# A two-layer transformer on eight cores: casts from the twelfth tile, two weight loads in the preceding stage, GpSimd's expert-stage order changed

## The chip, the cores and the metric

The kernel runs on the 8 cores of one Trainium2 chip. Each core computes one batch element by itself (2048 tokens of 1024 features); the cores exchange nothing. The metric is the device time of the slowest core, in microseconds (us).

## The reference, cut to what matters

```python
x = x + attn0(layernorm(x))        # 16 heads of 64, rotary positions, biases
x = x + moe(layernorm(x))          # 16 experts + a shared expert
x = x + attn1(layernorm(x))        # 16 heads, no rotary positions
x = x + ffn(layernorm(x))          # 4096 hidden, weights alpha * sign(w)

def moe(h):                        # h: 2048 x 1024 of one batch element
    scores = softmax(h @ gate_w.T)              # 2048 x 16
    w, idx = top_k(scores.T, 256)               # each expert takes 256 tokens
    for e in range(16):
        t = h[idx[e]]
        out[idx[e]] += ((gelu(t @ Wg[e].T) * (t @ Wu[e].T)) @ Wd[e].T) * w[e]
    return out + (gelu(h @ Ws_g.T) * (h @ Ws_u.T)) @ Ws_d.T   # 2048 hidden
```

The inputs are float32. The kernel computes the matrix products on bfloat16 copies, and weights are turned into bfloat16 by the DMA that loads them.

## The kernel before, in words

Each engine runs one program, written out by hand, that waits on semaphores; there is no scheduler. GpSimd (POOL) issues the DMAs that convert float32 to bfloat16, that gather or that add into DRAM, all on its one queue (q0, software_dynamic); SyncE (SP) issues the plain ones on q1. An engine issues in program order, so a GpSimd instruction that waits holds back all DMAs behind it. One buffer of 204 KB a partition, the arena, is laid out anew for each stage by `layout`.

The stages, in the order of the program for layer 0, then the same for layer 1 with the last one exchanged:

*Values and projections, then attention* (`ab_pe`, `ab_act`, `ab_dve`, `ab_gp`, `ab_sp`). Sixteen tiles of 128 tokens are loaded (`xr`, a ring of four, by SP, L637), their statistics taken (`a_stats`, L393), normalised (`a_normalise`, L404), transposed on TensorE (L257) and multiplied by the values' weights `wv` (L268). `wv` comes in two halves (L592), with the bias row `bvr` (L595). VectorE takes the statistics of tile c + 1 before it normalises tile c. From tile 3 on, query and key projections (L283) run beside, in 64 units of eight matmuls; for layer 0 each is rotated (L290, L435, L560). A pair of heads has eight units; its weights `wqk` (two buffers, L536) are issued by GpSimd at the end of the eight units two pairs ahead. Attention has 512 steps, 64 for a pair of heads: two score matmuls (L307), one exponential on ScalarE (L385), two value matmuls (L318). One unit of projections runs beside eight steps, twelve steps and a pair ahead of its use, so that the units end at step 435.

In layer 0 GpSimd also issues the casts: 64 DMAs (`cast`, L581) that turn `wd` in DRAM into `wdc`, bfloat16 in DRAM, 1 MB written each. Eight go out at tiles 3, 5, 7, 9, 11, 13, 14 and 15 (`EARLY_CASTS`), the others one a unit from unit 5, left out at each tenth unit; 60 in this stage. The output projection's `wo` goes on the same queue after unit 14. In layer 1, GpSimd turns the last layer's weights into signs there (`sign`).

*Output projection* (`c_pe` and so on). Sixteen tiles: matmuls with `wo` (L768), the residual `cr`, statistics, normalising (L839), transposes (L780) and, in layer 0, the gate's logits (L793, L799). Layer 0's normalised tiles are stored to DRAM as `xlnd` by GpSimd (L745); the experts gather from there. Between those stores GpSimd issues the first half of the shared expert's weights, two quarters of three loads each: at tiles 3, 6, 9 and 12, 13, 14 (L747 to L757). At the end VectorE waits for all stores before it clears `scw` (L868), which lies where their sources were.

*Experts* (`m_pe`, `m_act`, `m_dve`, `m_gp`, `m_sp`), layer 0 only. The work is 32 groups in `ORDER`: eight shared groups of 256 tokens over the first half of the shared hidden units (`a`), then 16 expert groups (`e`) with eight shared groups over the second half (`b`) between them, the last `b` at the end. An `e` group has 16 steps, the others 8; 384 steps in all, the eight `a` groups being steps 0 to 63. A step is 16 matmuls for gate and up (L967), a GELU (L1053), a product (L1113) and four matmuls down (L983). A finished group is copied out of PSUM (L1043, L1046, L1067, L1069) and added into `xres` in DRAM by GpSimd (`m_add`, L1144 for experts by index, L1150 for shared groups); each add waits until the one before has landed. VectorE runs the top-k of the gate scores in the steps 6 to 54, two operations a step, and forms `idx` at step 54. GpSimd then gathers the first two experts' tokens (L1158); TensorE transposes expert 0's in steps 58 and 61 (L994).

Weights: gate and up come as 120 loads of 1 MB into a ring of six slots (`load`, L1168), each of which waits until its slot's last user is through. `wdc` comes through a ring of three (`wh`) on SP's queue, and so do eight up chunks of experts 14 and 15 (`LATE`), which GpSimd first casts to `wuc` in DRAM (L1173), along with the last four chunks of `wd`. These twelve are issued in pairs: one pair ahead of group 0's add, one behind each of the adds of groups 0 to 4. The shared expert's second half, six loads (L1177), goes out after the adds of groups 6 and 7 (`m_gp`).

Into layer 1: GpSimd issues the last expert's scatter, then `wv`, `bvr` and `wqk`, and the last shared group's add at tile 0. VectorE takes the statistics of tiles 0 and 1 and normalises tile 0 (`a_first`, L1131) before it copies the last group out; TensorE waits for that copy before the first transposes. SP's first x load waits until the last expert's scatter has landed (L636).

## Time and profile before

| | us |
|---|---|
| median of three runs | 3715.79 |
| lowest, highest run | 3627.29, 3771.05 |
| the profiled execution | 3607.55 |
| its span on the slowest core, core 5 | 3605.9 |
| spans of the eight cores | 3582.4 to 3605.9 |
| TensorE busy (matmul) | 3072.3 |
| VectorE, ScalarE, GpSimd busy | 1464.7, 1545.3, 949.8 |
| bytes moved by DMA | 526.98 MB, mean 146 GB/s |

The stages on core 5: values and first attention to about 768 us, output projection to 881, experts to 2313, second attention to about 3053, and the rest to the end. Times are from the start of the span. In the timeline a row gives start, length, engine, line, operation, output<-input and count, and in square brackets the idle time of the engine before it and what ended that. `arena` stands for any tile in the arena, `ps` for PSUM.

### The profile page before, as it was taken

What the parts mean: (1) busy time and instruction counts of PE and PEld (TensorE: products, weight loads), DVE (VectorE), ACT (ScalarE), POOL (GpSimd) and SP (SyncE); (2) the same over time, 40 slices, a digit from 0 to 9 for tenths busy, and PEclk for the clock granted to TensorE, in tenths of its full rate; (3) what the DMA queues carried; (4) which work ended last, traced back from release to release, by engine and by line L of the source; (5) the groups of instructions that cost most, each with busy time, mean ns of one, the idle gap of its engine ahead of it and who ended that gap; (6) DMA issues with size and microseconds to landing.
All of it is one profiled execution on the core that took longest, in us unless ns stands there. A gap on an engine that the chain in (4) does not pass through costs nothing.

```text
span 3605.9 us, 53000 instructions; the slowest of 8 cores (3582.4 to 3605.9 us)
## 1 busy us (share of the span) xinstructions
PE 3072.3 (85%) x18214; PEld 1604.9 (45%) x18214; DVE 1464.7 (41%) x1995; ACT 1545.3 (43%) x1837; POOL 949.8 (26%) x844
## 2 busy tenths in 40 slices
PE   5899999988975888888577768799999998899998
PEld 2322222235643666666444445442222222466665
DVE  3476677654870112111111111246677777601011
ACT  2488888962210111111001101138888887233332
POOL 2333333224011111111111111136555554511010
PEclk8999999999997899999788888899999999999999
DMA  9999876439997999999999998625444445931010
GB/s 165 118 123 117 106 106 106 82 96 234 146 120 142 199 195 201 190 193 199 199 200 197 203 202 202 167 82 160 144 132 149 138 136 144 278 129 48 24 48 24
DMA packets 107902, 526.98 MB, mean 146 GB/s; under 512 B 13824, under 2 KB 14208, under 8 KB 78464
## 3 DMA queue, kind: packets, MB, share of 16 engines
q0 software_dynamic: 40352, 277.96, 50.4%
q1 hardware_dynamic: 67296, 245.63, 21.0%
q8 instruction: 160, 2.62, 0.3%
q14 instruction: 94, 0.77, 0.1%
HBM read 675.65 MB, written 155.19 MB: 230 GB/s over the span
## 4 chain that ended last, share of the span: by engine, by line
PE 55%; DMA 27%; DVE 6%; DVEq 4%; issue 3%; ACT 2%; POOL 2%; another core or an unknown queue 1%; SPq 0%; ACTq 0%; POOLq 0%
DMA arena<-wu 16%; PE ps L318 11%; PE ps L967 9%; PE ps L1258 6%; PE ps L307 6%; PE ps L1244 6%; PE ps L283 5%; PE ps L983 4%; DMA xres<-arena 4%; PE ps L268 2%; ACT arena L385 2%; DMA arena<-x 2%; PE ps L768 2%; DVEq L472 2%; DMA arena<-wuc 2%
## 5 line engine op out<-in xcount | busy, mean ns | idle before, releaser
L385 ACT ACTIVATE arena<-ps,mneg 128x1024 bf16<-128x1024 f32 x1024 | 1093.7, 1118 | 147.3 <-PE ps L307 145.0
L967 PE MATMUL ps<-arena 128*128 128x256 bf16 x6144 | 789.1, 284 | 277.1 <-DMA arena<-wu 156.4
L967 PEld LDWEIGHTS ps<-arena 128*128 128x128 bf16 x6144 | 620.1, 102 | 468.8 <-issue 314.4
L1053 ACT ACTIVATE arena<-ps 128x256 bf16<-128x256 f32 x384 | 147.2, 383 | 1223.7 <-PE ps L967 1219.1
L318 PE MATMUL ps<-arena 128*128 128x512 bf16 x2048 | 604.9, 388 | 58.0 <-DVE arena L468 57.1
L1113 DVE TENSOR_TENSOR arena<-arena,ps 128x256 bf16<-128x256 bf16 x384 | 160.2, 418 | 1052.2 <-ACT arena L1053 1044.9
L307 PE MATMUL ps<-arena 64*128 64x512 bf16 x2048 | 402.0, 388 | 31.6 <-ACT arena L385 24.6
L983 PE MATMUL ps<-arena 128*128 128x512 bf16 x1536 | 415.8, 399 | 12.9 <-DVE arena L1113 9.7
L283 PE MATMUL ps<-arena 128*128 128x512 bf16 x1024 | 375.1, 382 | 5.9 <-DVE nm L441 5.9
L307 PEld LDWEIGHTS ps<-arena 64*128 64x128 bf16 x2048 | 103.1, 93 | 458.5 <-issue 458.5
L550 POOL TENSOR_TENSOR arena<-arena 128x512 bf16<-128x512 bf16 x128 | 136.9, 1069 | 575.0 <-DVE arena L425 352.7
L1282 ACT ACTIVATE arena<-ps,b1c,a 128x256 bf16<-128x256 f32 x256 | 144.2, 564 | 309.3 <-PE ps L1244 309.3
L1258 PE MATMUL ps<-arena 128*128 128x512 bf16 x1024 | 262.0, 380 | 9.3 <-DVE arena L1291 3.9
L1244 PE MATMUL ps<-arena 128*128 128x256 bf16 x2048 | 266.2, 274 | 1.4 <-ACT arena L889 1.4
L318 PEld LDWEIGHTS ps<-arena 128*128 128x128 bf16 x2048 | 128.8, 98 | 299.3 <-issue 271.2
L587 POOL TENSOR_SCALAR arena<-arena 128x1024 bf16<-128x1024 f32 x64 | 232.9, 3640 | 28.3 <-DMA w2s<-arena 23.4
L1244 PEld LDWEIGHTS ps<-arena 128*128 128x128 bf16 x2048 | 201.5, 98 | 78.6 <-issue 2.2
L477 DVE RECIPROCAL arena<-arena 128x512 f32<-128x512 f32 x64 | 214.6, 3353 | 5.2
L983 PEld LDWEIGHTS ps<-arena 128*128 128x128 bf16 x1536 | 153.0, 102 | 140.1 <-issue 39.8
L1168 POOL DMA_DIRECT2D arena<-wg x64 | 42.6, 693 | 652.7 <-PE ps L967 623.1
L1291 DVE TENSOR_TENSOR arena<-ps,arena 128x1024 f32<-128x1024 f32 x16 | 18.8, 1218 | 427.2 <-PE ps L1258 427.2
L441 DVE TENSOR_REDUCE nm<-ps 128x1 f32<-128x512 f32 x128 | 88.5, 691 | 242.7 <-PE ps L297 241.1
(143 smaller groups left out, 2611.0 us busy)
## 6 DMA issues: line engine op xcount, KB each, us to landing
wdc<-wd POOLq DMA_DIRECT2D x64, 1024.0 KB, 18.8
arena<-wdc SPq DMA_DIRECT2D x64, 1024.0 KB
arena<-wg POOLq DMA_DIRECT2D x64, 1024.0 KB, 37.7
arena<-wu POOLq DMA_DIRECT2D x56, 1024.0 KB, 43.0
arena<-x SPq DMA_DIRECT2D x32, 512.0 KB, 8.4
xres<-arena POOLq DMA_DIRECT2D x32, 512.0 KB
arena<-xres SPq DMA_DIRECT2D x32, 512.0 KB, 7.7
arena<-w1t SPq DMA_DIRECT2D x32, 512.0 KB, 4.2
```

The costliest lines, as they stand in the source:

```text
L283: mm = t.matmul(bank(k, 6 + un % 2), k.wqk[p % 2][:, i, ts(u % 2)], k.xln[:, i, ts(u // 2, 512)], start=(i == 0), stop=(i == DC - 1))
L307: mm = t.matmul(bank(k, 2 * (n % 2) + h), k.kk[p % 2][ts(h, 64), ts(it % 16)], k.q[p % 2][ts(h, 64), ts(it // 16, 512)], start=True, stop= ...
L318: mm = t.matmul(bank(k, 4 + h), k.v[kc][:, p * 192 + h * 64:p * 192 + h * 64 + 128], k.p[n % 6][:, ts(h, 512)], start=(kc == 0), stop=(kc ...
L385: s.activation(k.p[n % 6], bank(k, 2 * (n % 2), 2), AF.Exp, bias=k.mneg[p % 2][:], scale=0.125).then_inc(k.ex, 1)
L477: v.reciprocal(k.den, k.den)
L587: g.tensor_scalar(k.sgo[j % 2], k.sgi[j % 2], 3e38, 1.0, ALU.mult, ALU.min).then_inc(k.sg_p, 1)
L967: mm = t.matmul(bank(k, n % 3)[:, ts(kind, 256)], w[:, ts((fs % 4) * 8 + i)], x, start=(i == 0), stop=(i == DC - 1))
L983: mm = t.matmul(bank(k, 4 + 2 * t2 + h), k.hh[n % 4][:, ts(t2)], w[:, (fs % 4) * 1024 + h * 512:(fs % 4) * 1024 + (h + 1) * 512], start=(f ...
L1053: s.activation(k.hh[n % 4], bank(k, n % 3)[:, 0:256], AF.Gelu).then_inc(k.gl, 1)
L1113: v.tensor_tensor(h, h, bank(k, n % 3)[:, 256:512], ALU.mult).then_inc(k.hv, 1)
L1244: mm = t.matmul(bank(k, n % 3)[:, 0:256], k.s1[:, j, ts(i)], k.xln[:, i, ts(g, 256)], start=(i == 0), stop=(i == DC - 1))
L1258: mm = t.matmul(bank(k, 4 + 2 * t2 + h), k.fh[n % 4][:, ts(t2)], k.s2[j][:, ts(h, 512)], start=(j == 0), stop=(j == NJ - 1))
```

## The change

The casts start at tile 11, go on each tile to 15 and then at every unit from 5 to 63, so that all 64 are issued in the first attention. `wv` gets a function of its own, `values_weights`; for layer 1 it is called in the expert stage, in front of the last expert's add, after all up steps of expert 14. The shared expert's loads get one too, `m_shared`: the first quarter is issued behind unit 63 of the first attention, the second at tiles 4, 7 and 10 of the output projection. In the expert stage the casts to `wuc` are eight, in pairs behind the adds of groups 0 to 3; the second half's shared loads go out in two threes, each ahead of one of the adds of groups 6 and 7. `a_first` normalises tile 0 before the statistics of tile 1; in the second layer the last group's copy stands between the two halves of tile 0. Buffers move in the arena so that these loads have room.

```diff
-    k.xr = [V((80 + 4 * i) * KB, D, F32) for i in range(4)]
-    k.wv = [V(off * KB, DC * 512).rearrange("p (i d) -> p i d", i=DC) for off in (188, 102)]
+    k.xr = [V((88 + 4 * i) * KB, D, F32) for i in range(4)]
+    k.wv = [V(off * KB, DC * 512).rearrange("p (i d) -> p i d", i=DC) for off in (192, 80)]
...
-    k.wsg = [V((112 + 8 * i) * KB, 4096) for i in range(2)]
-    k.wsu = [V((128 + 8 * i) * KB, 4096) for i in range(2)]
-    k.wsd = [V((144 + 8 * i) * KB, 4096) for i in range(2)]
-    k.slot = [V((160 + 8 * i) * KB, 4096) for i in range(5)] + [V(80 * KB, 4096)]
+    k.wsg = [V(off * KB, 4096) for off in (176, 120)]
+    k.wsu = [V(off * KB, 4096) for off in (152, 136)]
+    k.wsd = [V(off * KB, 4096) for off in (144, 112)]
+    k.slot = [V(off * KB, 4096) for off in (192, 80, 160, 168, 128, 184)]
...
     a_stats(k, v, l, 0)
+    a_normalise(k, v, l, 0)
     a_stats(k, v, l, 1)
-    a_normalise(k, v, l, 0)
...
-EARLY_CASTS = [3, 5, 7, 9, 11, 13, 14, 15]
+def values_weights(k, g, l):
+    for h in range(2):
+        g.dma_start(out=k.wv[h], in_=k.dram[f"wv{l}"][h].rearrange("p (i d) -> p i d", i=DC)).then_inc(
+            k.wv_ld[h], 16)
+        if h == 0:
+            g.dma_start(out=k.bvr, in_=k.dram[f"bv{l}"]).then_inc(k.bv_ld, 16)
+
+
+EARLY_CASTS = [11, 12, 13, 14, 15]
...
         g.wait_ge(k.xr_ld[1], 16)
-    for h in range(2):
-        g.dma_start(out=k.wv[h], in_=k.dram[f"wv{l}"][h].rearrange("p (i d) -> p i d", i=DC)).then_inc(
-            k.wv_ld[h], 16)
-        if h == 0:
-            g.dma_start(out=k.bvr, in_=k.dram[f"bv{l}"]).then_inc(k.bv_ld, 16)
+        values_weights(k, g, l)
     weights(0)
...
             unit(un)
-        if l == 0 and un % 10 < 9 and un < NU - 1:
-            cast(len(EARLY_CASTS) + un - 5 - un // 10)
+        if l == 0 and un < NU:
+            cast(len(EARLY_CASTS) + un - 5)
         if un < NU and un % 8 == 7:
...
             sign(un - 8)
+        if l == 0 and un == NU - 1:
+            g.wait_ge(k.rp_q, NU)
+            for kind in range(3):
+                m_shared(k, g, 0, 0, kind)
...
             g.dma_start(out=k.xlnd[ts(c), :], in_=k.xn[c % 2]).then_inc(k.xn_st[c % 2], 16)
-            if c == 3:
-                g.dma_start(out=k.wsg[0], in_=k.dram["wsg"][0]).then_inc(k.sh_ld[0], 16)
-            if c == 6:
-                g.dma_start(out=k.wsu[0], in_=k.dram["wsu"][0]).then_inc(k.sh_ld[0], 16)
-            if c == 9:
-                g.dma_start(out=k.wsd[0], in_=k.dram["wsd"][0]).then_inc(k.sh_ld[0], 16)
-            if c == 12:
-                g.dma_start(out=k.wsg[1], in_=k.dram["wsg"][1]).then_inc(k.sh_ld[1], 16)
-            if c == 13:
-                g.dma_start(out=k.wsu[1], in_=k.dram["wsu"][1]).then_inc(k.sh_ld[1], 16)
-            if c == 14:
-                g.dma_start(out=k.wsd[1], in_=k.dram["wsd"][1]).then_inc(k.sh_ld[1], 16)
+            if c in (4, 7, 10):
+                m_shared(k, g, 0, 1, (c - 4) // 3)
...
-LATE = [(ex, q, 1) for ex in (14, 15) for q in range(4)] + [(15, q, 2) for q in range(4)]
+LATE = [(ex, q, 1) for ex in (14, 15) for q in range(4)]
 CAST = [(ex, q, kind) for ex in range(E) for q in range(4) for kind in range(2) if (ex, q, kind) not in LATE]
...
             evac(g - 1)
-    a_first(k, v, 1)
+    a_stats(k, v, 1, 0)
     evac(NG - 1)
+    a_normalise(k, v, 1, 0)
+    a_stats(k, v, 1, 1)
...
+def m_shared(k, g, half, q, kind):
+    dst, src = ((k.wsg, "wsg"), (k.wsu, "wsu"), (k.wsd, "wsd"))[kind]
+    g.dma_start(out=dst[q], in_=k.dram[src][2 * half + q]).then_inc(k.sh_ld[q], 16)
+
+
 def m_gp(k, g):
...
         ex, q, kind = LATE[i]
-        dst = k.wuc[i] if kind == 1 else k.wdc[ex * 4 + q]
-        g.dma_start(out=dst, in_=k.dram[("wg", "wu", "wd")[kind]][ex, q]).then_inc(k.wl_cv, 16)
-
-    def shared(half, q, kind):
-        dst, src = ((k.wsg, "wsg"), (k.wsu, "wsu"), (k.wsd, "wsd"))[kind]
-        g.dma_start(out=dst[q], in_=k.dram[src][2 * half + q]).then_inc(k.sh_ld[q], 16)
+        g.dma_start(out=k.wuc[i], in_=k.dram["wu"][ex, q]).then_inc(k.wl_cv, 16)
 
     g.wait_ge(k.c_lgt, TC)
     for c in range(NSLOT):
         load(c)
-    late(0)
-    late(1)
     for gr in range(6):
         m_add(k, g, gr)
-        if 2 * gr + 3 < len(LATE):
-            late(2 * gr + 2)
-            late(2 * gr + 3)
+        if 2 * gr + 1 < len(LATE):
+            late(2 * gr)
+            late(2 * gr + 1)
     for i in range(2):
         g.wait_ge(k.xn_st[i], 16 * 8)
     g.wait_ge(k.tk_ev, 1)
     gather(0)
     gather(1)
-    m_add(k, g, 6)
-    m_add(k, g, 7)
     for q in range(2):
         g.wait_ge(k.dn_mm, 56 + 4 * (q + 1))
         for kind in range(3):
-            shared(1, q, kind)
+            m_shared(k, g, 1, q, kind)
+        m_add(k, g, 6 + q)
     for ex in range(E):
...
                 m_add(k, g, group_of("e", ex - 1))
+    g.wait_ge(k.up_mm, BASE[group_of("e", E - 2)] + 16)
+    values_weights(k, g, 1)
     m_add(k, g, group_of("e", E - 1))
 
 
 def m_sp(k, s):
     s.wait_ge(k.c_tr, TC)
     s.dma_start(out=k.anti, in_=k.dram["anti"]).then_inc(k.anti_ld, 16)
-    s.wait_ge(k.wd_cv, 16 * (4 * E - 4))
+    s.wait_ge(k.wd_cv, 16 * 4 * E)
     for c in range(len(HALF)):
```

## Rows read from the trace of the kernel before

**Rows 1.** Windows by stage: us, busy time and count by engine, granted clock, DMA share, GB/s.
```profile
200.00:300.00 100.00, 93.64 (x432) 27.95 (x431) 71.46 (x79) 87.58 (x82) 32.30 (x35) 1.00 0.99 120
...
950.00:960.00 10.00, 9.27 (x66) 6.12 (x67) 9.50 (x15) 1.44 (x4) 0.00 (x0) 1.00 0.92 125
...
1110.00:1120.00 10.00, 10.00 (x82) 7.81 (x81) 1.68 (x4) 3.36 (x6) 0.44 (x1) 1.00 0.01 2
...
1200.00:1400.00 200.00, 185.06 (x1391) 136.18 (x1389) 39.20 (x79) 32.09 (x73) 32.69 (x38) 0.95 1.02 198
```

**Rows 2.** Tile x: the times from issue to landing of its 32 loads.
```profile
DMA to landing us min/median/max: 3.2/8.4/36.4
```

**Rows 3.** Timeline, TensorE, first layer: the two long stops and eight value matmuls further on.
```profile
76.33 1.01 PE L257 MATMUL ps<-identb,arena 128*128 128x128 bf16 x8 [16.10 <-DVE arena L404]
...
77.14 3.62 PE L268 MATMUL ps<-arena 128*128 128x512 bf16 x8
...
84.83 1.89 PE L268 MATMUL ps<-arena 128*128 128x512 bf16 x8
...
123.92 1.01 PE L257 MATMUL ps<-identb,arena 128*128 128x128 bf16 x8 [4.42 <-DVE arena L404]
```

**Rows 4.** Tile wd: its casts, duration of one issue, first and last start.
```profile
L581 POOL DMA_DIRECT2D wdc<-wd x60: 516/547/605, 20.9 to 682.0; - x60
...
L1173 POOL DMA_DIRECT2D wdc<-wd x4: 1162/1174/1183, 1020.1 to 1046.8; - x4
```

**Rows 5.** Timeline, VectorE and then TensorE, at the start of the expert stage.
```profile
893.80 0.91 DVE L868 MEMSET arena<- 48x1024 f32 x1 [9.88 <-DMA xlnd<-arena]
...
895.42 3.57 PE L967 MATMUL ps<-arena 128*128 128x256 bf16 x16 [8.31 <-DVE arena L1113]
```

**Rows 6.** Timeline, TensorE and GpSimd by turns: idx, a group's add, the gather, its use.
```profile
1061.42 1.87 PE L983 MATMUL ps<-arena 128*128 128x512 bf16 x4 [2.97 <-DVE idx L1105]
...
1072.23 1.81 POOL L1150 DMA_DIRECT2D xres<-arena  x2 [24.24 <-DMA xres<-arena]
...
1074.32 1.10 POOL L1158 DMA_INDIRECT arena<-xlnd,idx  x1 [0.27 <-issue]
...
1095.45 1.01 PE L994 MATMUL ps<-identb,arena 128*128 128x128 bf16 x8 [22.16 <-DMA arena<-xlnd,idx]
```

**Rows 7.** Timeline: step 62, the add of group 7, the fourth quarter of expert 0.
```profile
1106.34 1.91 PE L967 MATMUL ps<-arena 128*128 128x256 bf16 x16
...
1119.56 1.74 POOL L1150 DMA_DIRECT2D xres<-arena  x2 [23.45 <-ACT arena L1046]
...
1180.35 1.87 PE L967 MATMUL ps<-arena 128*128 128x256 bf16 x8 [37.31 <-DMA arena<-wg]
...
1186.93 1.86 PE L967 MATMUL ps<-arena 128*128 128x256 bf16 x8 [4.72 <-DMA arena<-wu]
```

**Rows 8.** Timeline, TensorE and then VectorE, from the experts into the second attention.
```profile
2310.62 2.75 PE L983 MATMUL ps<-arena 128*128 128x512 bf16 x12
...
2329.68 1.01 PE L257 MATMUL ps<-identb,arena 128*128 128x128 bf16 x8 [16.31 <-DVE arena L1069]
...
2334.85 3.06 PE L268 MATMUL ps<-arena 128*128 128x512 bf16 x8
...
2319.28 1.29 DVE L393 BATCH_NORM_STATS2 stt<-arena 128x6 f32<-128x512 f32 x2 [7.44 <-DMA arena<-xres]
...
2328.21 1.22 DVE L1069 COPY arena<-ps 128x1024 f32<-128x1024 f32 x1
```

**Rows 9.** Waits of TensorE: us in total, times, longest.
```profile
PE ps L967 <- DMA arena<-wuc: 20.6, 6, 8.3
```

**Rows 10.** Cores: span and clock; the waits of core 4's TensorE for normalised tiles.
```profile
core 4: 3600.0 us, clock 0.938
...
PE ps L257 <- DVE arena L404: 34.0, 3, 16.4
```

**Rows 11.** DMA issues in 200 to 300 us: count, KB each, median us to landing.
```profile
wdc<-wd POOLq DMA_DIRECT2D x9, 1024.0 KB, 25.8
```

More of the change, by code:

```diff
@@ L158, in layout @@
     k.xln = V(0, DC * T).rearrange("p (i t) -> p i t", i=DC)
-    k.xr = [V((80 + 4 * i) * KB, D, F32) for i in range(4)]
-    k.xh = [V((96 + 2 * i) * KB, D) for i in range(2)]
-    k.bvr = V(100 * KB, D, BF16, 1)
-    k.wv = [V(off * KB, DC * 512).rearrange("p (i d) -> p i d", i=DC) for off in (188, 102)]
+    k.xr = [V((88 + 4 * i) * KB, D, F32) for i in range(4)]
+    k.xh = [V((104 + 2 * i) * KB, D) for i in range(2)]
+    k.bvr = V(202 * KB, D, BF16, 1)
+    k.wv = [V(off * KB, DC * 512).rearrange("p (i d) -> p i d", i=DC) for off in (192, 80)]
     k.v = [V(32 * KB + c * 3 * KB, NP * 192) for c in range(TC)]
@@ L175, in layout @@
     k.sq = [V((164 + i) * KB, 512) for i in range(4)]
-    k.wqk = [V((172 + 4 * i) * KB, 2048).rearrange("p (i c) -> p i c", i=DC) for i in range(2)]
-    k.cos, k.sin = V(180 * KB, T), V(184 * KB, T)
+    k.wqk = [V(off * KB, 2048).rearrange("p (i c) -> p i c", i=DC) for off in (172, 184)]
+    k.cos, k.sin = V(176 * KB, T), V(180 * KB, T)
     k.nat = [V((144 + 4 * i) * KB, D, F32) for i in range(2)]
     k.sgo = [V((156 + 2 * i) * KB, D) for i in range(2)]
-    k.sgi = [V((180 + 4 * i) * KB, D, F32) for i in range(2)]
+    k.sgi = [V((176 + 4 * i) * KB, D, F32) for i in range(2)]
     k.wo = V(188 * KB, DC * D).rearrange("p (i d) -> p i d", i=DC)
-    k.cr = [V(off * KB, D, F32) for off in (172, 176, 32, 36)]
+    k.cr = [V(off * KB, D, F32) for off in (172, 184, 32, 36)]
     k.x1 = [V((48 + 4 * i) * KB, D, F32) for i in range(3)]
@@ L208, in layout @@
     k.s2p = [V(off * KB, n * D).rearrange("p (j c) -> p j c", j=n)
-             for off, n in ((180, 4), (40, 4), (32, 4), (48, 4), (56, 6), (76, 8), (102, 2))]
+             for off, n in ((176, 4), (40, 4), (32, 4), (48, 4), (56, 6), (76, 8), (102, 2))]
     k.s2 = [part[:, j, :] for part in k.s2p for j in range(part.shape[1])]
```

## The prediction

> **What bounds the kernel now.** I read the windows by stage first, then in each stage the engine timelines for the wait that ends last. In the first attention the 16 DMA engines are occupied (share 0.99 in 200 to 300 us) by the casts of `wd`, but TensorE and ScalarE set the pace: 82 exponentials in 100 us, 1.22 us a step. In the expert stage DMA is the bound: from 1200 to 1400 the share is 1.02 at 198 GB/s and TensorE waits for weights. Two stretches inside that stage differ: around 950 VectorE is busy 9.50 of 10 us (the top-k), and from 1110 to 1120 the DMA engines stand idle (share 0.01), just before the stretch that they bound [rows 1]. So bytes taken off a DMA queue count only where a wait for them shows; I looked for those waits.
>
> There are five. (1) First layer, normalising and values: an x tile lands after up to 36.4 us, the shortest after 3.2 [rows 2]; TensorE stands still for 16.10 us, later for 4.42, and its next eight matmuls take 3.62 us where eight take 1.89 further on [rows 3]. Casts of `wd` are in the queue from 20.9 us on [rows 4]. (2) At the start of the expert stage VectorE waits 9.88 us for stores of `xlnd`, which lie behind three shared-weight loads on GpSimd's queue, and TensorE 8.31 [rows 5]. (3) TensorE waits 22.16 us for the first expert's gather; GpSimd issues it at 1074.32, though TensorE shows `idx` done at 1061.42, because it stood 24.24 us in a group's add [rows 6]. (4) The fourth quarter of expert 0 waits 37.31 us for its gate and 4.72 for its up weights [rows 7]. (5) Into the second attention TensorE stands 16.31 us, VectorE 7.44 before that for an x tile [rows 8].
>
> **The change part by part** (profiled execution: 3607.55 us, span 3605.9, the core is 5).
>
> *Casts from tile 11.* The casts at tiles 3, 5, 7 and 9 go; 11 to 15 now have five instead of four, and every later unit one. At tile 8 only `wv`, `wqk`, cos and sin are left beside x, and they have landed by then. The 16.10 us and the slow matmuls behind them (3.62 - 1.89 = 1.7) go: 17.8. The second stop is 4.42 + 1.7 = 6.1; there five casts now lie beside x tiles 14 and 15, but no backlog from before. Bounds: it goes wholly, or stays; I leave 1.5 of it, nearer to the low end because the casts at 5, 7 and 9 no longer lie ahead. Core 5: 17.8 + 6.1 - 1.5 = 22.4 us. The new order of the first two tiles makes stats 1 start about 3 us later; TensorE waits for `wv` then, which hides it. The later casts cost nothing as long as attention sets the pace (below, third rival). Sixty-four casts now end in attention where 60 did.
>
> *Shared weights earlier.* Three loads move to unit 63 of attention, where the queue has only casts; three to tiles 4, 7 and 10, so that none is in front of the last stores of `xlnd`. VectorE's 9.88 us go, TensorE's 8.31, and its next 16 matmuls take 1.91 us [rows 7] in place of 3.57 [rows 5]: 10.0 us. Below: nothing, if the stores are slow by themselves. I take 10, as nothing else stands ahead of them on that queue; next to come is VectorE's own fill of the scores.
>
> *GpSimd's order in the expert stage.* Eight casts follow the first four adds instead of twelve around six; the four casts of `wd` at 1020 to 1046 [rows 4] and with them the long adds are gone. The eight shared groups don't get shorter by that: VectorE's top-k paces them [rows 1]. The gather goes out when `idx` is there, 1061.4 in old time, 13 us earlier, onto a queue that has run dry. TensorE needs it at 1095.45 - 22.16 = 1073.3, 12 us later. A gather's landing on an idle queue isn't shown; its bounds are the shortest x tile's 3.2 us [rows 2] and this gather's 21 (1074.32 to 1095.45), so of the 22.16 between 0 and 9 stay; I leave none, nearer to the tile, as the casts are gone: 22 us.
>
> *Shared weights of the second half before the adds of groups 6 and 7.* Before, they were issued after the add at 1119.56, and the gate weights behind them let TensorE on at 1180.35 [rows 7]: 59 us for six loads, an add and the gate load, 8.4 MB, 7.1 us a MB. Now the first three need only step 62, which starts at 1106.34: 14.7 us earlier, in the idle stretch [rows 1]. Group 6's add, which ran in it, now lies between them: 1.05 MB, 7.4 us. So the wait shrinks by 7.3 to 14.7; I take 10. From there on DMA sets the pace to the end of the stage, so every microsecond that its start moves is kept.
>
> *Values' weights beside expert 15.* Two loads, 2.1 MB, move from behind the last scatter to the start of expert 15. Its `wuc` loads run on SP's queue; TensorE waits 20.6 us in all for `wuc`, six times [rows 9]. Added there: between 0 (they fit into gaps) and 2.1 x 7.1 = 15 us. I take 7, since only part of expert 15 waits for loads. The Trainium skill ("DMA: Bandwidth & Descriptors", "Issuing engines are not separate DMA queues") says that DMAs of different issuers interleave on the same 16 engines, which speaks against this move; the x tile's 36.4 us on SP's queue, with casts on GpSimd's, agrees. By the rule alone all 15 us would be paid, and the sum would be 8 us higher.
>
> *Into the second attention.* Without `wv` in the way x tile 0 lands within some 4 us; VectorE does stats 0, then copies the last group out before normalising 0 and stats 1. TensorE's last matmul ends at 2313.4 (2310.62 + 2.75). The first transposes follow VectorE's copy (1.22) and one normalising, the value matmuls the stats of two more tiles (1.29 each, near 1.9 with the small operations behind, an estimate), a normalising and eight transposes (1.01): about 2322 in place of 2334.85 [rows 8], 13 us. Bounds: 5 (x still late behind the scatter) to 16.31 + 3.
>
> *Sum on core 5:* -22.4 - 10 - 22 - 10 + 7 - 13 = -70.4, to 3535.5. Core 4 ends at 3600.0 and has only the long x stop (16.4 us its longest) [rows 10]; 16.4 + 1.7 - 1.5 = 16.6 there makes -64.6, to 3535.4. The slowest of eight will be a little later: 3538, and with 1.65 us around the span **3540 us**, 1.9% below the profiled execution. That execution lies 108 us under the median of the three runs shown, and 20 under the lowest of them.
>
> **The rivals.**
>
> *More is given back, 3505.* Expert 0's loads run at the 198 GB/s of the windows [rows 1], 5 us a MB: the wait of part (4) ends 20 to 28 us earlier than I reckon, and `wv` fits into gaps (7 more). For it: the steady rate. Against: the same loads took 7.1 us a MB.
>
> *Part is swallowed, 3575.* The gather still waits for a busy queue (10 to 20 us of the 22), x tile 15 stops TensorE for 6, `wv` costs 15. For it: each of these shows long landings now. Against: the queue is dry at 1110 even with twelve casts.
>
> *Slower, 3660: the casts outrun the queue in the first attention.* They now come every unit, 8 x 1.22 = 9.76 us, and `wqk` of the next pairs stands behind them on GpSimd's queue. It is issued nine units (88 us) before its use, the last time at unit 47, after 42 paced casts. With some 30 us queued from the start, TensorE loses 42 x (c - 9.76) + 30 - 88 us for a cast of c us; the gain of 67 is gone at c = 12.7, and at c = 14 the loss is 120, which gives 3660. For it: 25.8 us median landing in 200 to 300 [rows 11], so two or three are in flight. Against: nine landed in those 100 us together with `wo` and a `wqk`, so c is under 11.1. The Trainium skill ("HBM Reference", "Bandwidth") gives a core beside a busy neighbour some 358 GB/s; a cast reads 2.1 MB and writes 1.05, an estimate of 8.8 us by that page, under the pace.
>
> **How the numbers follow.** The forecast has 0.60, the first rival 0.20, the second 0.14, the third 0.04; 0.02 is for no effect (the loads are hidden anyway). 2%, about what a measurement of this kernel can tell from no change, is the line at 3535. The forecast lies 5 us above it with some 20 either way, so 0.27 of its 0.60 goes to faster: faster 0.27 + 0.20 = 0.47, same 0.33 + 0.14 + 0.02 = 0.49, slower 0.04. The forecast's own terms reach from 3495 (all low bounds) to 3575. The range starts there and ends at 3650, since a median can lie as far above a profiled execution as before's 108: 3540 + 108.
>
> **What would show it.** Right: TensorE has no stop near 60 us in the first layer; VectorE's fill of the scores follows its softmax at once; the gather goes out within 1 us of `idx`; the DMA share has no hole before the second shared half, and the wait in expert 0's fourth quarter is near 30 us; a little more waiting for `wuc` in expert 15; some 9 us from the expert stage's last matmul to the first value matmul. Wrong: a stop for `wqk` in the first attention, a gather that still takes 20 us, or an expert stage from step 80 to the last group that takes more than now.

## The result, and the profile after

The changed kernel is faster by 1.6%: a ratio of 0.9844 to the kernel before, with a 95% interval of 0.9802 to 0.9886. On the same chip its runs took 3567.74 and 3573.76 us against 3627.29 and 3627.35, some 57 us less; the forecast was 67 us (1.9%) below a profiled execution of 3607.55. The medians, 3625.1 of four runs against 3671.57, and the cores 0 to 3 of one variant below (wv_back), hold executions in which something slowed a whole die whatever the kernel was; those are left out of the ratio and of the reading.

The profiled execution took 3567.74 us; its cores span 3534.8 (core 5) to 3566.1 (core 6). I read it by the same stages. The table gives the mean of eight cores, worked out from the starts in each core's TensorE timeline; the last column is a second profile of the same kernel (after_again, below). Each profile is one execution.

| stage (mean of eight cores, us) | before | after | again |
|---|---|---|---|
| 6th to 7th value tile (the stop near 60 us) | 21.6 | 5.8 | 5.8 |
| 7th to 14th value tile | 43.3 | 50.2 | 49.9 |
| attention begins | 149.2 | 140.5 | 140.8 |
| attention; output projection | 612.3; 112.2 | 612.5; 111.7 | 612.9; 111.7 |
| expert stage, steps 0 to 4 | 18.5 | 9.6 | 9.6 |
| steps 55 to 60 (`idx`, gather) | 38.7 | 14.4 | 14.6 |
| steps 75 to 77 (expert 0, fourth quarter) | 48.6 | 40.1 | 41.8 |
| step 80 to expert 14 | 973.3 | 982.1 | 972.7 |
| expert 15 | 51.1 | 57.1 | 59.0 |
| last step to first value matmul of layer 1 | 24.5 | 14.0 | 13.8 |
| end | 3593.5 | 3550.8 | 3543.3 |

All six parts of the change show at their places, five at about the size forecast. The exception comes first. Timeline of the slowest core, 6, TensorE, then VectorE, then SP's issues; it answers to [rows 3]:

```profile
120.21 1.01 PE L257 MATMUL ps<-identb,arena 128*128 128x128 bf16 x8 [18.03 <-DVE arena L404]
121.02 2.98 PE L268 MATMUL ps<-arena 128*128 128x512 bf16 x8
124.25 1.90 PE L268 MATMUL ps<-arena 128*128 128x512 bf16 x8
...
117.32 1.29 DVE L393 BATCH_NORM_STATS2 stt<-arena 128x6 f32<-128x512 f32 x2 [19.71 <-DMA arena<-x]
...
83.40 0.33 SPq L645 DMA_DIRECT2D arena<-x  x1
```

The 16.10 us near 60 us are gone, but x tile 15, issued at 83.40, is there only when VectorE's wait for it ends, at 117.32: TensorE stands still for 18.03 us where before's second stop was 4.42 (on core 5; no other core of before has one there). Core 7, which has the same program, in the same views:

```profile
93.05 1.28 DVE L393 BATCH_NORM_STATS2 stt<-arena 128x6 f32<-128x512 f32 x2
...
78.92 0.33 SPq L645 DMA_DIRECT2D arena<-x  x1
```

The DMA issues around these two rows, core 6 and then core 7, give the time from issue to landing of that one tile:

```profile
arena<-x SPq DMA_DIRECT2D x1, 512.0 KB, 33.8
...
arena<-x SPq DMA_DIRECT2D x1, 512.0 KB, 5.8
```

So core 7 issues it 4.5 us earlier, has it 28 us sooner after the issue, and has no stop. Cores 0, 3, 4 and 6 are hit, one of each pair of neighbours 0/1, 2/3, 4/5, 6/7: in each the one that issues later (82.5 to 83.7, against 78.9 to 80.5). Against its own casts each core issues the tile alike (cores 6 and 7 both 0.3 us ahead of their second cast), so a core's own order does not decide it; what does is not shown. Attention then begins at 151.3 to 152.8 us on the hit cores and at 128.3 to 129.8 on the others. Of the 15.7 us won near 60 us, 6.9 are lost again here on the mean, and all of them on the hit cores, which are also the four that end last.

The rest of core 6's timeline, in this order: VectorE's fill of the scores and TensorE's entry into the experts [rows 5]; `idx`, gather and expert 0's transposes [rows 6]; the second shared half and expert 0's fourth quarter [rows 7]; the way into the second attention [rows 8]:

```profile
881.04 0.91 DVE L866 MEMSET arena<- 48x1024 f32 x1 [0.19 <-issue]
878.20 5.40 PE L965 MATMUL ps<-arena 128*128 128x256 bf16 x48 [0.24 <-issue]
...
1047.49 1.86 PE L981 MATMUL ps<-arena 128*128 128x512 bf16 x4 [2.97 <-DVE idx L1103]
1048.24 1.10 POOL L1163 DMA_INDIRECT arena<-xlnd,idx  x1 [21.20 <-DVE idx L1103]
1059.95 0.61 PE L992 MATMUL ps<-identb,arena 128*128 128x128 bf16 x8
...
1070.38 0.60 POOL L1155 DMA_DIRECT2D arena<-wsg  x1 [17.23 <-PE ps L981]
...
1072.06 1.89 POOL L1150 DMA_DIRECT2D xres<-arena  x2
1080.72 0.56 POOL L1155 DMA_DIRECT2D arena<-wsg  x1 [6.78 <-PE ps L981]
...
1136.78 1.86 PE L965 MATMUL ps<-arena 128*128 128x256 bf16 x8 [30.53 <-DMA arena<-wg]
1143.08 1.86 PE L965 MATMUL ps<-arena 128*128 128x256 bf16 x8 [4.44 <-DMA arena<-wu]
...
2283.47 2.75 PE L981 MATMUL ps<-arena 128*128 128x512 bf16 x12
2290.08 0.61 PE L257 MATMUL ps<-identb,arena 128*128 128x128 bf16 x8 [3.86 <-DVE arena L404]
2295.18 3.05 PE L268 MATMUL ps<-arena 128*128 128x512 bf16 x8
...
2286.17 1.29 DVE L393 BATCH_NORM_STATS2 stt<-arena 128x6 f32<-128x512 f32 x2 [1.48 <-DMA arena<-xres]
```

The fill follows with no wait (9.88 before). The gather goes out 0.75 us after TensorE shows `idx` done (12.9 before), and the transposes that had waited 22.16 us have no wait at all. The gather's two DMAs now land after 5.2 us in the median, where core 5 of before, in the same view, has 18.1:

```profile
arena<-xlnd,idx POOLq DMA_INDIRECT x2, 5.2
...
arena<-xlnd,idx POOLq DMA_INDIRECT x2, 18.1
```

The quarter waits 30.53 instead of 37.31. From TensorE's last matmul to the first value matmul it is 2295.18 - 2286.22 = 9.0 us, where it was 21.5. Core 6's windows by stage, TensorE's waits, and the DMA issues of 200 to 300 us, to set beside core 5's [rows 1, 9, 11]:

```profile
200.00:300.00 100.00, 93.64 (x433) 27.88 (x433) 71.55 (x76) 88.64 (x83) 30.48 (x33) 1.00 1.02 121
1060.00:1070.00 10.00, 10.00 (x87) 7.52 (x85) 2.83 (x6) 1.89 (x5) 0.00 (x0) 1.00 0.01 2
1200.00:1400.00 200.00, 168.31 (x1246) 122.77 (x1245) 34.76 (x71) 28.38 (x65) 27.35 (x35) 0.91 1.01 197
```

```profile
PE ps L965 <- DMA arena<-wuc: 26.2, 6, 9.2
```

```profile
wdc<-wd POOLq DMA_DIRECT2D x9, 1024.0 KB, 46.7
...
arena<-wqk POOLq DMA_DIRECT2D x1, 512.0 KB, 37.5
```

The expert stage is as DMA-bound as before (share 1.01, 197 GB/s). TensorE waits 5.6 us more for `wuc`; its timeline puts 9.4 of the 26.2 us into expert 15 (on core 5 of before 6.3 of 20.6), the rest into expert 14. On the mean of cores the wait in expert 15 is 10.4 us (5.9 before). A cast now takes 46.7 us to land in that window, not 25.8, and `wqk` 37.5; no core's TensorE waits for it yet. One hole stayed: from 1060 to 1070 the DMA engines are idle (share 0.01), between the gather and the shared loads.

### The profile page after: what moved, and what is told of

Its sections match the earlier page's. It is cut to its first block, busy times and chain, and to the rows that moved or that the text cites. A ratio compares the mean times of both kernels' runs of the same rounds, so it can differ in the third digit from the quotient of the medians.

```text
span 3566.1 us, 53002 instructions; the slowest of 8 cores (3534.8 to 3566.1 us)
## 1 busy us (share of the span) xinstructions
PE 3067.6 (86%) x18214; PEld 1603.8 (45%) x18214; DVE 1458.4 (41%) x1995; ACT 1545.5 (43%) x1837; POOL 949.2 (27%) x844
## 4 chain that ended last, share of the span: by engine, by line
PE 50%; DMA 30%; DVE 7%; DVEq 6%; issue 3%; ACT 2%; POOL 2%; another core or an unknown queue 0%; ACTq 0%; POOLq 0%; SPq 0%
PE ps L318 11%; DMA arena<-wu 9%; DMA xres<-arena 8%; PE ps L307 6%; PE ps L1257 6%; DMA xres<-arena,idx 6%; PE ps L1243 6%; PE ps L965 5%; PE ps L283 5%; PE ps L268 3%; PE ps L981 2%; ACT arena L385 2%; PE ps L766 2%; DMA arena<-wuc 2%; DVEq L472 2%
## 5 line engine op out<-in xcount | busy, mean ns | idle before, releaser
L307 PE MATMUL ps<-arena 64*128 64x512 bf16 x2048 | 403.3, 389 | 31.3 <-ACT arena L385 24.4
L981 PE MATMUL ps<-arena 128*128 128x512 bf16 x1536 | 415.9, 399 | 11.2 <-DVE arena L1111 7.7
L595 POOL TENSOR_SCALAR arena<-arena 128x1024 bf16<-128x1024 f32 x64 | 232.8, 3637 | 38.6 <-DMA w2s<-arena 33.8
## 6 DMA issues: line engine op xcount, KB each, us to landing
arena<-wdc SPq DMA_DIRECT2D x64, 1024.0 KB, 14.7
```

The source lines that it names most:

```text
L307: mm = t.matmul(bank(k, 2 * (n % 2) + h), k.kk[p % 2][ts(h, 64), ts(it % 16)], k.q[p % 2][ts(h, 64), ts(it // 16, 512)], start=True, stop= ...
L595: g.tensor_scalar(k.sgo[j % 2], k.sgi[j % 2], 3e38, 1.0, ALU.mult, ALU.min).then_inc(k.sg_p, 1)
L981: mm = t.matmul(bank(k, 4 + 2 * t2 + h), k.hh[n % 4][:, ts(t2)], w[:, (fs % 4) * 1024 + h * 512:(fs % 4) * 1024 + (h + 1) * 512], start=(f ...
```

## The experiments

There are two theories at first. One: the loss in the first stage is made by the casts at tiles 11 to 15, and the rest is as forecast. Its rival: the x loads are late by themselves, or the casts' lateness costs nothing at the end, since the expert stage waits for loads anyhow. The runs are from three chips, on which the kernel before took 3604.45 to 3608.74 us in the median; each ratio is to that kernel on the same chip. Where stages are compared, each variant is one profile, set beside after_again.

**casts_behind_x**: all five early casts behind the last x tile.

```diff
-        if l == 0 and c in EARLY_CASTS:
-            cast(EARLY_CASTS.index(c))
+        if l == 0 and c == TC - 1:
+            for i in range(len(EARLY_CASTS)):
+                cast(i)
```

> All five early casts are issued at tile 15, after x tile 15 has landed; everything else is the changed kernel. Theory: the casts at tiles 11 to 14 hold up x tile 15, so that cores 0, 3, 4 and 6 begin attention at 151 to 153 us and the others at 128 to 130. Then here no core stops at tile 15, all eight begin attention at 126 to 131 us, and the slowest core ends 12 to 22 us sooner than the changed kernel's 3566, near 3548. Rival: x tile 15 is late by itself, as cores that share memory load at once; then four cores still begin at about 152 and the end stays within 5 us of 3566.

Ratio 0.9865 (0.9828 to 0.9901), profiled at 3550.71. The stop is gone on all cores, attention begins at 130.8 us (128 to 133), and core 6's x tile 15 lands 3.4 us after its issue: so the casts make the stop, not the loads. But attention took 618.0 us where the changed kernel needs 612.5, the output projection 115.8 for 111.7, and the end is at 3543.0 on the mean. Core 6's issues of 200 to 300 us, and a wait of its TensorE from 140 to 760:

```profile
wdc<-wd POOLq DMA_DIRECT2D x11, 1024.0 KB, 70.2
arena<-wqk POOLq DMA_DIRECT2D x2, 512.0 KB, 63.0
```

```profile
PE ps L283 <- DMA arena<-wqk: 3.2, 2, 2.1
```

Five casts at once, sooner than before, put the queue 70 us behind, and `wqk` becomes late: 1.4 to 6.9 us of waiting on each of the eight cores, 4.1 on their mean. That is the third rival, in small. With the slower output projection it eats the 10 us by which attention begins sooner than in after_again, whose mean end is 3543.3.

**casts_62**: as that, the last two casts behind the add of group 4 in the expert stage, and `wv` of layer 1 only behind the 13th up step of expert 15.

```diff
...
-        if l == 0 and un < NU:
+        if l == 0 and un < NU - 2:
...
+        if gr == 4:
+            for i in (62, 63):
+                g.dma_start(out=k.wdc[i], in_=k.dram["wd"][i // 4, i % 4]).then_inc(k.wd_cv, 16)
...
```

> The changed kernel with four edits: the five early casts at tile 15; units 62 and 63 without a cast; the last two casts of wd behind group 4's add in the expert stage; the values' weights at step 13 of expert 15. Theory: the queue takes about 10 us a cast while all cores cast, so 64 of them with wqk and wo do not fit behind tile 15, and the kernel with five casts at tile 15 pays for it with late wqk and late first shared loads (attention 618 us and output projection 116, on the mean of cores, against 613 and 112). Two casts fewer take some 20 us off the backlog: median landing of a cast in 400 to 600 us about 55 in place of 73 to 76, attention 612 to 614, output projection 112 to 113, so that the 10 us from the first tiles are kept at the start of the expert stage (855 us on the mean of cores against 865), and the end is 3520 to 3535 on the mean. Rival: attention in step on all cores is slower by memory, whatever the backlog; then attention stays at 616 or more.

Ratio 0.9868 (0.9799 to 0.9936), an interval too wide to set it beside the others. The output projection is back at 111.4, so its 4 us in casts_behind_x came from the last two casts; moved, they cost nothing (steps 55 to 59 in 11.2 us). Casts still land after some 75 us and attention still takes 618.0, which I had not expected: leaving casts out at the end doesn't shorten a queue that is long from the start.

**three_casts**: as casts_62, with three casts at tile 15 in place of five, and the others one a unit.

```diff
...
-EARLY_CASTS = [11, 12, 13, 14, 15]
+EARLY_CASTS = [15, 15, 15]
...
```

> Three casts at tile 15, one at each unit from 5 to 63, the last two behind group 4's add; the values' weights at step 13 of expert 15; the rest is the changed kernel. The kernel with 62 casts left out the last two, and the median landing stayed at 75 us, since what piles up is there from tile 15 on. Theory: the clump of five is the pile; with three the landing in 200 to 600 us is 20 us shorter, near 55, wqk lands after 45 to 50 us, no wait for it is left, attention takes 612 to 614 us on the mean of cores (618 with five), and the start of the expert stage is 853 to 858. With expert 15 at 50 to 54 us the mean end is 3528 to 3536, some 10 us under the changed kernel's second trace (3543), and the ratio to the kernel before is 0.978 to 0.984. Rival: the lead at the start of the expert stage is eaten by the loads there, which go at the pace of memory that all cores share; then the mean end is that of the kernel with the later values' weights alone (3535) or more.

Ratio 0.9829 (0.9809 to 0.985), runs of 3537.57 to 3544.11. Attention begins at 131.3 (129 to 133) and takes 612.4; the mean end is 3529.2, the lowest of all variants. Core 6's issues of 200 to 300 us:

```profile
wdc<-wd POOLq DMA_DIRECT2D x11, 1024.0 KB, 51.5
arena<-wqk POOLq DMA_DIRECT2D x2, 512.0 KB, 44.4
```

At 44 us `wqk` is in time, and so it is at 51.0 (500 to 600 us): no core waits for it. At 63 it was not.

**casts_back**: the casts' old places at tiles 3, 5, 7, 9, 11, 13, 14 and 15, then one a unit to unit 60.

```diff
-EARLY_CASTS = [11, 12, 13, 14, 15]
+EARLY_CASTS = [3, 5, 7, 9, 11, 13, 14, 15]
...
-        if l == 0 and un < NU:
+        if l == 0 and un < NU - 3:
```

> Casts at tiles 3, 5, 7, 9, 11, 13, 14, 15 as before and at units 5 to 60, 64 in all; the rest is the changed kernel. Theory: the stop of 16 us near 60 us returns on all cores (fifth to sixth tile 21 to 23 us against 6), the two clusters go, attention begins at 145 to 157 us on all cores, and the backlog in attention is larger than before the change, 35 to 50 us of landing in 400 to 600 us against 9 to 14, as the pace is one cast a unit. On the slowest core this costs no more than 5 us against the changed kernel; on the mean 6 to 10.

```profile
76.54 1.01 PE L257 MATMUL ps<-identb,arena 128*128 128x128 bf16 x8 [15.70 <-DVE arena L404]
```

TensorE's timeline (core 5) has the old stop. Attention begins at 148.6 us (146 to 155, no two groups of cores), against 140.5 and 140.8 in the two profiles of the changed kernel. So the changed places are worth 8 us on the mean of the cores at the start of attention, not the 17 to 22 forecast. At the end, 3553.6, it is 2.8 us behind the one and 10.3 behind the other: what the end feels of the 8 is not settled by that.

**after_again**: the changed kernel once more, unaltered, beside the variants.

> The changed kernel once more. It tells how much of the 9 us that it loses from step 80 to expert 14 (982 us on the mean of cores against 973 before) belongs to the kernel and how much to the execution: 979 to 985 again if to the kernel, 970 to 976 if the first trace was a slow one. Theory of the two clusters: one core of each pair that shares memory (0 or 1, 2 or 3, 4 or 5, 6 or 7) again begins attention near 152 us and the other near 129.

3552.31. The stops come again, in part on other cores (2, 4 and 6; cores 0 and 1 share one: attention begins at 140.2 and 141.1 there), so the two groups are less regular than I expected. Step 80 to expert 14 took 972.7 us, as before's 973.3, and over the thirteen profiles of this case it took 970.3 to 974.5, but for the 982.1 of the changed kernel's first. So those 9 us don't belong to the kernel. They may belong to the chip of the first result: there the kernel before took 3627.29 and 3627.35, and 3596.00 to 3616.61 in the runs that are read beside these variants.

**wv_later** and **wv_later_timed**: `wv` of layer 1 behind the 13th up step of expert 15.

```diff
-    g.wait_ge(k.up_mm, BASE[group_of("e", E - 2)] + 16)
+    g.wait_ge(k.up_mm, BASE[group_of("e", E - 1)] + 13)
```

> The values' weights of layer 1 wait for step 13 of expert 15 in place of the end of expert 14's up steps. Theory: their 2.1 MB beside expert 15's loads are what makes expert 15 longer (57 us on the mean of cores against 51 before), while their absence behind the last scatter is what shortens the way into the second attention (15 us from the last step to the first value matmul, 25 before). Then expert 15 takes 50 to 53 us here and the way stays at 14 to 17 us: 4 to 7 us gained. Rival: expert 15 is longer because the whole stage runs behind on memory; then it stays at 56 to 58. A second rival: the later load runs into the x tiles, and the way goes back to 20 to 25 us.

> The changed kernel with the values' weights of layer 1 at step 13 of expert 15, timed. Theory: 4 to 8 us under the changed kernel, a ratio of 0.979 to 0.985 to the kernel before; expert 15 takes 50 to 54 us and the way into the second attention 14 to 17, as in its first trace. If the ratio is above 0.987, the 8 us of the first trace were the execution's.

3549.03 in the first; timed, a ratio of 0.983 (0.9807 to 0.9853). Core 1's waits in wv_later, then in after_again:

```profile
PE ps L965 <- DMA arena<-wuc: 20.5, 5, 7.4
...
PE ps L965 <- DMA arena<-wuc: 27.9, 6, 9.0
```

Expert 15 takes 51.7 and 51.9 us (59.0 in after_again), the way into layer 1, from the last step to the first value matmul, 14.6 and 13.6 (13.8): the cost of the early load goes, its gain stays.

**wv_back**: `wv` of layer 1 behind the last scatter, as before.

```diff
-    g.wait_ge(k.up_mm, BASE[group_of("e", E - 2)] + 16)
-    values_weights(k, g, 1)
     m_add(k, g, group_of("e", E - 1))
+    values_weights(k, g, 1)
```

> The values' weights of layer 1 again behind the last expert's scatter; the rest is the changed kernel. Theory: expert 15 takes 50 to 53 us (57 to 59 in the changed kernel, 51 before) and the way from the last step to the first value matmul is longer than the changed kernel's 15 but, with only one tile's statistics ahead of the last copy, shorter than 25: about 20 to 23. So it ends within 3 us of the changed kernel: the early load by itself gives nearly nothing. Rival: the 10 us of the way come from the copy's new place alone; then it is 15 to 17 here and the kernel gains 6.

Cores 4 to 7 alone are read: expert 15 in 51.3 us, the way into layer 1 in 21.6 on their mean, ends at 3546.4 where after_again's four end at 3540.9. Core 7's waits (in after_again 29.0 us in 5) and its way into layer 1:

```profile
PE ps L965 <- DMA arena<-wuc: 22.9, 6, 9.3
```

```profile
2254.76 2.75 PE L981 MATMUL ps<-arena 128*128 128x512 bf16 x12
2268.94 1.01 PE L257 MATMUL ps<-identb,arena 128*128 128x128 bf16 x8 [11.43 <-DVE arena L404]
```

So the move as made gives 7.8 us behind the experts (21.6 - 13.8) and takes 7.7 inside them (59.0 - 51.3): nearly nothing by itself. The 5.5 us at the end are one execution's and too few to settle its sign.

**adds_first**: the adds of groups 6 and 7 ahead of all six shared loads.

```diff
+    m_add(k, g, 6)
+    m_add(k, g, 7)
     for q in range(2):
...
-        m_add(k, g, 6 + q)
```

> The adds of groups 6 and 7 go back in front of the six shared loads of the second half; everything else is the changed kernel. Theory: the order alone brings expert 0's fourth quarter forward by 8 us on the mean of cores (from step 75 to step 77: 40 us in the changed kernel, 49 before), so here step 75 to 77 takes 46 to 50 us. If the loads set the pace from there to the end, the start of expert 14 is later by the same 6 to 10 us; if the stage has a rate of its own that eats the lead (the changed kernel loses 9 us of its lead between step 80 and expert 14), expert 14 starts no more than 3 us later.

Timeline of core 5, TensorE:

```profile
1139.41 1.87 PE L965 MATMUL ps<-arena 128*128 128x256 bf16 x8 [37.23 <-DMA arena<-wg]
```

The quarter waits 37.23 us again. Step 80 comes at 1146.9 on the mean, 6.1 later than in after_again, and expert 14 6.7 later. The lead is real, and the DMA-bound stage keeps it, as the nearly constant length from step 80 to expert 14 says too.

**late_back**: four casts of `wd` again in the expert stage, twelve late casts in the old order.

```diff
-        if l == 0 and un < NU:
+        if l == 0 and un < NU - 4:
...
-LATE = [(ex, q, 1) for ex in (14, 15) for q in range(4)]
+LATE = [(ex, q, 1) for ex in (14, 15) for q in range(4)] + [(15, q, 2) for q in range(4)]
...
+    late(0)
+    late(1)
     for gr in range(6):
         m_add(k, g, gr)
-        if 2 * gr + 1 < len(LATE):
-            late(2 * gr)
-            late(2 * gr + 1)
+        if 2 * gr + 3 < len(LATE):
+            late(2 * gr + 2)
+            late(2 * gr + 3)
```

> Twelve casts in the expert stage again, one pair ahead of group 0's add and one behind each of the adds of groups 0 to 4, and 60 in attention; the shared loads' place ahead of the adds of groups 6 and 7 stays. Theory: these casts alone delay the gather; TensorE stops for it again some 20 us (steps 55 to 59 take 32 to 35 us against 11 in the changed kernel and 34 before), and expert 0's fourth quarter waits less for it, since the loads go out no earlier than now relative to the steps: the start of expert 1 is 15 to 25 us later than the changed kernel's. Rival: the gather was held up by the adds' own order; then steps 55 to 59 stay below 20 us.

Timeline of core 2, GpSimd and TensorE:

```profile
1054.06 1.82 POOL L1150 DMA_DIRECT2D xres<-arena  x2 [16.54 <-DMA xres<-arena]
...
1056.18 1.09 POOL L1163 DMA_INDIRECT arena<-xlnd,idx  x1 [0.30 <-issue]
...
1071.11 1.01 PE L992 MATMUL ps<-identb,arena 128*128 128x128 bf16 x8 [13.12 <-DMA arena<-xlnd,idx]
```

Here the add stands in front of the gather again, and the transposes wait 13.12 us. So it is on cores 0, 2, 5 and 6, which enter the expert stage at 867 to 878 us. Cores 1, 3, 4 and 7 enter at 851 to 855, and there only the gather's landing is slow (13.9 to 19.9 us for the first of its two DMAs). Core 7, GpSimd and TensorE:

```profile
1024.76 1.09 POOL L1163 DMA_INDIRECT arena<-xlnd,idx  x1 [7.18 <-DVE idx L1103]
...
1041.97 1.01 PE L992 MATMUL ps<-identb,arena 128*128 128x128 bf16 x8 [4.64 <-DMA arena<-xlnd,idx]
```

On the mean steps 55 to 59 take 22.3 us (25.8 and 18.7 in the two groups), against 11.1 and before's 33.8: the twelve casts make half of the old stop, less than I expected. What the other half went with isn't shown. The second shared quarter's old place at the end of the output projection doesn't make it alone: with it, but with the eight casts, shared_back has 11.4 us here. The two together weren't tried. Of the 11.6 us by which step 80 is late, 11.0 are left at expert 14.

**shared_back**: the first shared half at tiles 3, 6, 9, 12, 13 and 14 of the output projection, as before.

```diff
-        if l == 0 and un == NU - 1:
-            g.wait_ge(k.rp_q, NU)
-            for kind in range(3):
-                m_shared(k, g, 0, 0, kind)
...
-            if c in (4, 7, 10):
-                m_shared(k, g, 0, 1, (c - 4) // 3)
+            if c in (3, 6, 9):
+                m_shared(k, g, 0, 0, (c - 3) // 3)
+            if c in (12, 13, 14):
+                m_shared(k, g, 0, 1, c - 12)
```

> The first half of the shared weights again at tiles 3, 6, 9, 12, 13 and 14 of the output projection; the rest is the changed kernel. Theory: VectorE waits again some 8 to 10 us for the stores of the normalised tiles, and the first four steps of the expert stage take 17 to 20 us on the mean of cores (9.6 in the changed kernel, 18.6 before); nothing else moves, so the expert stage from step 4 on is 7 to 10 us later than without. Rival: the stores are late because the six slots' loads follow them; then the steps stay at 10 to 12.

Timeline of core 3, VectorE and TensorE:

```profile
884.15 0.91 DVE L864 MEMSET arena<- 48x1024 f32 x1 [6.25 <-DMA xlnd<-arena]
...
885.77 3.57 PE L963 MATMUL ps<-arena 128*128 128x256 bf16 x16 [4.69 <-DVE arena L1109]
```

The fill waits for the stores again; steps 0 to 4 take 17.0 us for 9.6. An earlier start of this execution makes up 2.4 of the 7.4 us; of the other 5.0, 4.6 are left at step 80, 2.2 at expert 14, and none at the end (3542.6 against 3543.3). I had expected 7 to 10 from step 4 on. But a change of 2.4 us from step 80 to expert 14 is within what other profiles show there (970.3 to 974.5), and so small a rest at the end is one execution's: whether this lead is kept is open.

## Why the prediction was right and where it was wrong

*First tiles: the step that failed.* It was "I leave 1.5 of it, nearer to the low end because the casts at 5, 7 and 9 no longer lie ahead". The first half of that term held: the stop near 60 us went on all cores (21.6 to 5.8 us). But the casts beside x tiles 14 and 15 stop TensorE for 17.4 to 18.03 us on the four cores that are hit, above the bound of 6.1 that I had taken from before's second stop, and take some 7 us more than before on the mean. The row nearest to the new state was the first stop, 16.10 us: an x tile with casts ahead of it in the engines, the state that the change moves from x tile 8 to x tile 15. I took the smaller row because it stood at the same tile. casts_behind_x shows the cause (no cast beside x, no stop), casts_back the worth of the whole edit at the start of attention: 8 us, not 17 to 22. The second rival had the place ("x tile 15 stops TensorE for 6") and a third of the price.

*Later casts at no cost.* Held: attention 612.3 and 612.5. The third rival's mechanism is there all the same: on core 6 landings grow from 46.7 us (200 to 300) to 58.7 (500 to 600), so a cast takes a little over its pace of 9.76, about 10.1 (12 us more behind some 31 casts, an estimate), under the 12.7 at which that rival would have eaten the gain. The Trainium skill ("HBM Reference", "Specifications (TRN2)") gives each core of a pair some 358 GB/s, by which I had estimated 8.8 us; the rows say more.

*Shared weights earlier.* Forecast 10, measured 8.9, at the row named. Whether the end feels it is open (shared_back).

*GpSimd's order.* Forecast 22, measured 24: no wait for the gather is left, and its landing is near the low bound taken from the x tile (4.9 us for the first of its two DMAs). My reason, the casts and the long adds, makes half of it (late_back); the other half is not explained.

*Second shared half.* Forecast 10, bounds 7.3 to 14.7, measured 8.5 and 6.8, and adds_first shows the order to be the cause. The sign that I gave, no hole in the DMA share, was wrong: with the gather 13 us earlier the hole is only earlier too.

*`wv` beside expert 15.* Forecast +7, measured +6.0 and +7.9; the cost is avoidable (wv_later). The row it was sized from holds less of expert 15 than I read: of the 20.6 us of [rows 9], 14.4 lie in expert 14. The Trainium skill ("DMA: Bandwidth & Descriptors", "Issuing engines are not separate DMA queues") speaks against the move, and so far the trace agrees; by it alone it would have been 15.

*Into the second attention.* Forecast 13, measured 10.5 and 10.7 on the mean; the 9 us from matmul to matmul came as said.

*"Every microsecond that its start moves is kept."* Held for what moves inside the stage: 6.1 gave 6.7 (adds_first), 11.6 gave 11.0 (late_back), and from step 80 to expert 14 the length is the same within 4.2 us in twelve of thirteen profiles, though step 80 comes at 1133 to 1189 us in them. For a lead won before the stage, shared_back leaves it open.

*Sum.* Without the first tiles the forecast was -48 us; these terms measure -46 in the first profile and -43 in the second. With the first tiles at -8.7 and -8.4 instead of -17 to -22, and step 80 to expert 14 at +8.8 and -0.6, that makes -46 and -52; the mean end moved by -42.7 and -50.2. On core 5, for which the sum was made, it came out at 3534.8 instead of 3535.5, and that is luck: core 5 is not hit, so that its first tiles gave 27.9 us instead of 22.4, and layer 1 took 8.9 more than before; in the second profile it ended at 3542.5. On core 4, the second core of the sum, which is hit, the first tiles lost 3.1 us instead of gaining 16.6, and it ended at 3556.4 instead of 3535.4. By the bounds as written the terms reach from some 3520 to 3582, not from 3495 to 3575.

The forecast's ratio of 0.981 lies in the measured interval, the 1.6% on the side of "within 2%" that I held likelier by a hair. What failed beside the first tiles is the line itself: I wrote that 2% is about what a measurement can tell from no change, and held "same" the likelier by that; the four runs of the ratio told 1.56% from none, with 0.42% to either side.

*Open.* three_casts and wv_later_timed have the same ratio (0.9829, 0.983), though the second keeps the stop at x tile 15 on most cores of its profile, and their mean ends lie 11 us apart there (3529.2, 3540.2). That profiled execution, 3562.26, was the longest of its five, and the other four took 3541.16 to 3546.99 (on the mean of cores the five ends of each kernel average 3530.6 and 3535.4); whether the stop is seldom so broad, or its cores catch up, these runs don't tell. So neither is shown faster than the other, nor, with intervals that overlap, than the changed kernel.

## What to carry to other kernels

Price a background transfer that is moved off one deadline by the stop that it made there, not by the small wait that stands at the next deadline now. The place without a deadline (here behind the last x tile) is free only for as many as the queue's slack takes: three casts, not five. A load that is moved ahead into a stage bound by DMA can cost there what it saves later (7.7 us against 7.8 here); start it when the stage's last loads are out. And where cores fare unlike, make the sum for the core that will end last, which need not be the one that ends last now.

## What the runs showed of the hardware that was not expected

- Cores with the same program and the same order of issues fare unlike beside casts. With issues 4.5 us apart, x tile 15 lands 5.8 us after its issue on core 7 and 33.8 after it on core 6. In the changed kernel's first profile the later core of each pair 0/1, 2/3, 4/5, 6/7 is the slow one, but that is no rule: in wv_later_timed both cores of 2/3 and of 6/7 are hit, with issues 0.6 us apart, and in after_again cores 0 and 1, with issues 3.7 us apart, have it 24.4 and 21.5 us after them. That a pair shares something is argued from the first pattern alone; no run let one core of a pair alone cast.
- Casts queue up deeply and evenly: 46.7 us to land with five early ones spread over tiles, 70.2 with five at once, 51.5 with three, at nearly the same number of casts in 100 us (9, 11, 11; core 6, 200 to 300 us). At one cast a unit what was put ahead at the start is still ahead at 500 to 600 us (58.7, 75.8, 58.3); in before, with each tenth unit left out, core 5's landings fell from 25.8 to 9.2 by then.
- Two executions of one kernel differ by 9.5 us in the DMA-bound stage (982.1 and 972.7), more than most of the terms of the sum, though twelve of the thirteen profiles agree within 4.2 us there (970.3 to 974.5). Whether the odd one is the execution's or its chip's is open; either way a single pair of profiles can't settle a term of that size in that stage.
